# Product-key layer: pairs of token tiles in two stages, or single tiles with sparse and dense products alternating

## The edit

The layer is taken tile by tile. In each of a tile's 8 steps TensorE runs one spread of tile i, an eighth of the outputs of tile i-1 and an eighth of the hidden units of tile i+1, in this order. A hidden product has 128 moving columns in place of 256, and there are twice as many. VectorE no longer has a stage for selection: the selections of the next two tiles are cut into portions (`NEXT_QUOTA`, `LATER_QUOTA`) between the steps of this one. Before the loop less of the first selection is done while the layer's input is normalized (10 portions a tile, not 32), and the layer starts with the hidden units of one tile.

```diff
-NQ, NS = NC // 2, P // SUB
-TURN_FIRST = [4] + [13] * (GROUPS - 1)
-SIMILAR_AT = (12, 13, 14, 15)
-TURN_SECOND = 2
+NQ, NS = 8, P // SUB
+CQ = NC // NQ
+SIMILAR_AT = (2, 3)
+TURN_AT = 5
+NEXT_QUOTA = (24, 24, 6, 6, 200)
+LATER_QUOTA = (0, 0, 0, 0, 0, 24, 24, 24)
...
-            advance(selection, 32)
+            advance(selection, 10)
...
 def keyed_pe(e, m, s):
...
-        for h in range(2):
+        for h in range(CQ):
             for c in range(KD):
-                x = e.matmul(banks[:, b, h * G2:(h + 1) * G2], m.downT[:, c, (2 * q + h) * P:(2 * q + h + 1) * P],
-                             m.xnT[:, c, g * G2:(g + 1) * G2], start=(c == 0), stop=(c == KD - 1))
+                x = e.matmul(banks[:, b, h * P:(h + 1) * P], m.downT[:, c, (CQ * q + h) * P:(CQ * q + h + 1) * P],
+                             m.xnT[:, c, i * P:(i + 1) * P], start=(c == 0), stop=(c == KD - 1))
...
-    for g in range(GROUPS):
-        i0, i1 = 2 * g, 2 * g + 1
-        hidden(g, 0)
-        hidden(g, 1)
-        for q in range(NQ):
-            if g > 0:
-                for n in range(2):
-                    outputs(g - 1, n, q)
-            if 0 < q < NQ - 1:
-                hidden(g, q + 1)
...
-        for step in range(2 * NS):
-            spread(i0 + step // NS, step % NS)
-            if step == TURN_SECOND:
-                turn_over(i1)
-    for n in range(2):
-        for q in range(NQ):
-            outputs(GROUPS - 1, n, q)
+    for q in range(NQ):
+        hidden(0, q)
+    turn_over(0)
+    for i in range(NT):
+        for k in range(NS):
+            spread(i, k)
+            if i > 0:
+                outputs(i - 1, k)
+            if i + 1 < NT:
+                hidden(i + 1, k)
+                if k == TURN_AT:
+                    turn_over(i + 1)
+            if i + 2 < NT and k in SIMILAR_AT:
+                similar_pe(e, m, s, i + 2, SIMILAR_AT.index(k))
+    for q in range(NQ):
+        outputs(NT - 1, q)
...
 def keyed_dve(e, m, s, own, selections):
...
+    for i in range(NT):
+        if i + 1 < NT:
+            rest = rest_parts_dve(e, m, s, own, i + 1)
+        for k in range(NS):
+            weigh(i, k)
+            if k == 0 and i > 1:
+                add_out(i - 2)
+            if k + 2 < NS:
+                spread(i, k + 2)
+            elif i + 1 < NT:
+                advance(rest, 9)
+                spread(i + 1, k + 2 - NS)
+            if k < len(NEXT_QUOTA) and i + 1 < NT:
+                advance(selections[i + 1], NEXT_QUOTA[k])
+            if i + 2 < NT:
+                advance(selections[i + 2], LATER_QUOTA[k])
```

More of the change, by code:

```diff
@@ L1542, in keyed_pe, with outputs, hidden @@
     banks = m.banks
-    def outputs(g, n, q):
+    def outputs(i, q):
         if q == 0:
-            e.wait_ge(s["ld_up"], 16 * SPLIT)
-            e.wait_ge(s["weighed_hid"], NS * (2 * g + n + 1))
-            if g > 0:
-                e.wait_ge(s["out_added"], 2 * (g - 1) + n + 1)
-        for c in (2 * q, 2 * q + 1):
-            x = e.matmul(banks[:, B_OUT + n, 0:D], m.hid[:, c, n * P:(n + 1) * P], m.up[:, c, :],
+            e.wait_ge(s["weighed_hid"], NS * (i + 1))
+            if i == 0:
+                e.wait_ge(s["ld_up"], 16 * SPLIT)
+            if i > 1:
+                e.wait_ge(s["out_added"], i - 1)
+        for c in range(CQ * q, CQ * (q + 1)):
+            x = e.matmul(banks[:, B_OUT + i % 2, 0:D], m.hid[:, c, i % 2 * P:(i % 2 + 1) * P], m.up[:, c, :],
                          start=(c == 0), stop=(c == NC - 1))
-        x.then_inc(s[f"out{n}_done"], 1)
-    def hidden(g, q):
-        k, b = NQ * g + q, B_HID + q % 2
+        x.then_inc(s[f"out{i % 2}_done"], 1)
+    def hidden(i, q):
+        k = NQ * i + q
+        b = B_HID + k % 2
         if k == 0:
@@ L1586, in spread, with gelu @@
         x.then_inc(s["g_done"], 1)
-    for g in range(GROUPS):
-        i0, i1 = 2 * g, 2 * g + 1
-        hidden(g, 0)
-        hidden(g, 1)
-        for q in range(NQ):
-            if g > 0:
-                for n in range(2):
-                    outputs(g - 1, n, q)
-            if 0 < q < NQ - 1:
-                hidden(g, q + 1)
[L1598 to L1602, removed]
-        for step in range(2 * NS):
-            spread(i0 + step // NS, step % NS)
-            if step == TURN_SECOND:
-                turn_over(i1)
-    for n in range(2):
-        for q in range(NQ):
-            outputs(GROUPS - 1, n, q)
+    for q in range(NQ):
[14 more added lines that the diff above has]
+        outputs(NT - 1, q)
 def keyed_act(e, m, s):
     banks = m.banks
-    def gelu(g, q):
-        k = NQ * g + q
+    def gelu(i, q):
+        k, slot = NQ * i + q, slice(i % 2 * P, (i % 2 + 1) * P)
         e.wait_ge(s["hid_done"], k + 1)
[L1618 to L1621, removed]
+        if i > 1:
+            e.wait_ge(s[f"out{i % 2}_done"], NQ * (i // 2 - 1) + q + 1)
+        elif k == 0:
             e.wait_ge(s["mixed"], 2 * NT)
-        e.activation(m.hid[:, 2 * q:2 * q + 2, :].rearrange("p c t -> p (c t)"), banks[:, B_HID + q % 2, :], ACT.Gelu
-                     ).then_inc(s["gelu_done"], 1)
+        e.activation(m.hid[:, CQ * q:CQ * (q + 1), slot], banks[:, B_HID + k % 2, :].rearrange("p (c t) -> p c t", c=CQ),
+                     ACT.Gelu).then_inc(s["gelu_done"], 1)
     def turn_over(i):
@@ L1629, in turn_over, with keyed_dve @@
         if i > 1:
-            e.wait_ge(s["weighed_hid"], NS * (i // 2 * 2))
+            e.wait_ge(s["weighed_hid"], NS * (i - 1))
         e.copy(m.wpart[i % 2][:, 0, :], banks[:, B_TR, 0:P])
         e.copy(m.turn[i % 2].rearrange("p a n -> p (a n)"), banks[:, B_TR, P:3 * P]).then_inc(s["turn_copied"], 1)
[L1634 to L1646, removed]
+    for q in range(NQ):
+        gelu(0, q)
+    turn_over(0)
+    for i in range(NT - 1):
+        for k in range(NS):
+            gelu(i + 1, k)
+            if k == TURN_AT:
+                turn_over(i + 1)
+            if i + 2 < NT and k in SIMILAR_AT:
+                similar_act(e, m, s, i + 2, SIMILAR_AT.index(k))
+def keyed_dve(e, m, s, own, selections):
     banks = m.banks
@@ L1668, in weigh @@
         e.wait_ge(s["g_done"], NS * i + k + 1)
-        e.wait_ge(s["gelu_done"], NQ * (i // 2 + 1))
+        e.wait_ge(s["gelu_done"], NQ * (i + 1))
         e.tensor_tensor(m.hid[:, :, t0:t0 + SUB], m.hid[:, :, t0:t0 + SUB],
@@ L1675, in add_out @@
         e.tensor_tensor(m.x_sb[:, i, :], m.x_sb[:, i, :], banks[:, B_OUT + i % 2, 0:D], ALU.add).then_inc(s["out_added"], 1)
[L1677 to L1706, removed]
+    for kind in selections[0]:
+        if kind == "chain":
+            advance(selections[1], 6)
+    rest = rest_parts_dve(e, m, s, own, 0)
+    for _ in rest:
+        advance(selections[1], 6)
+    for k in range(2):
+        spread(0, k)
+    for i in range(NT):
+        if i + 1 < NT:
+            rest = rest_parts_dve(e, m, s, own, i + 1)
+        for k in range(NS):
+            weigh(i, k)
[10 more added lines that the diff above has]
+                advance(selections[i + 2], LATER_QUOTA[k])
     add_out(NT - 2)
@@ L1768, in dve_program @@
             experts1_dve(e, m, s, dve)
-            selection = select_dve(e, m, s, dve, 0)
-            norms_dve(e, m, s, dve, selection)
-            keyed_dve(e, m, s, dve, selection)
+            selections = [select_dve(e, m, s, dve, i) for i in range(NT)]
+            norms_dve(e, m, s, dve, selections[0])
+            keyed_dve(e, m, s, dve, selections)
         def act_program(e):
```

## The program it belongs to

```python
s1, i1 = jax.lax.top_k(sim[0], 16)
s2, i2 = jax.lax.top_k(sim[1], 16)
all_idx = (i1[..., :, None] * 64 + i2[..., None, :]).reshape(B, T, HEADS, 256)
all_scores = (s1[..., :, None] + s2[..., None, :]).reshape(B, T, HEADS, 256)
final_scores, pk = jax.lax.top_k(all_scores, 16)
final_idx = jnp.take_along_axis(all_idx, pk, axis=-1)      # of 4096 experts
wd = expert_down[final_idx]
wu = expert_up[final_idx]
hidden = jnp.einsum('btd,bthkd->bthk', x_norm, wd)
hidden = gelu(hidden) * relu(final_scores)
out = jnp.einsum('bthk,bthkd->btd', hidden, wu)
```

## The kernel as it stood

| | us |
|---|---|
| median of 3 runs | 1974.21 (1973.74 to 1975.14) |
| profiled execution, its own time | 1970.16 |
| its span in the trace | 1968.9 |
| TensorE busy with matmuls | 1752.3 (89%) |
| VectorE busy | 1280.8 (65%) |
| ScalarE busy | 413.1 (21%) |
| mean granted TensorE clock | 0.821 of 2.4 GHz |

### One profiled run, no edit

How to read it: one execution, slowest core, us unless ns; L and a number is a source line. 1 busy time by engine, 2 the same in 40 slices (tenths; PEclk the granted TensorE clock), 3 DMA queues, 4 the chain that set the end, 5 groups by cost and what they waited for, 6 DMA issues and landing times.

```text
span 1968.9 us, 38953 instructions
## 1 busy us (share of the span) xinstructions
PE 1752.3 (89%) x14224; PEld 1540.9 (78%) x14224; DVE 1280.8 (65%) x5267; ACT 413.1 (21%) x1434; POOL 142.7 (7%) x166
## 2 busy tenths in 40 slices
PE   7877689999954999997279999999999999999989
PEld 3444489999854999987159989798897988979888
DVE  5994511111134333222788999999999999999993
ACT  4884133333230111111230110201101011010100
POOL 0000011111061111101310000000000000000000
PEclk9996589999956999999676886958769597795957
DMA  6000445555364777773420000000000000000000
GB/s 211 12 1 11 155 161 177 197 185 186 123 215 152 258 253 249 252 272 105 134 99 2 2 6 2 1 7 1 7 2 1 7 1 7 2 1 7 1 7 6
DMA packets 90994, 171.18 MB, mean 87 GB/s; under 512 B 7989, under 2 KB 43701, under 8 KB 90422
## 3 DMA queue, kind: packets, MB, share of 16 engines
q1 hardware_dynamic: 83990, 150.07, 22.5%
q0 software_dynamic: 6816, 18.62, 3.1%
HBM read 152.15 MB, written 16.52 MB: 86 GB/s over the span
## 4 chain that ended last, share of the span: by engine, by line
PE 77%; DVE 9%; DMA 2%; issue 2%; POOL 2%; ACT 1%; DVEq 0%; POOLq 0%
PE banks L1584 21%; PE banks L1565 11%; PE banks L1138 11%; PE banks L1551 10%; PE banks L886 7%; PE banks L870 7%; PE banks L1163 3%; PE banks L636 2%; PE banks L1382 1%; DVE ybias L1472 1%; POOL hs L980 1%; DVE ybias L1466 1%; DVE weights L1462 1%; DMA hs<-rows_out,slots 1%; POOL weights L980 1%
## 5 line engine op out<-in xcount | busy, mean ns | idle before, releaser
L1584 PE MATMUL banks<-att 128*128 128x32 bf16 x6144 | 420.8, 250 | 26.2 <-DVE att L1662 26.0
L1584 PEld LDWEIGHTS banks<-att 128*128 128x128 bf16 x6144 | 414.4, 156 | 37.8 <-DVE att L1662 33.1
L1565 PE MATMUL banks<-weights 128*128 128x256 f32 x1024 | 255.3, 398 | 0.8 <-ACT weights L1303 0.8
L1551 PE MATMUL banks<-weights 128*128 128x256 f32 x1024 | 240.6, 382 | 0.0
L1565 PEld LDWEIGHTS banks<-weights 128*128 128x128 f32 x1024 | 205.4, 202 | 32.5 <-issue 2.1
L1551 PEld LDWEIGHTS banks<-weights 128*128 128x128 f32 x1024 | 196.0, 192 | 34.7 <-issue 8.6
L1624 ACT ACTIVATE weights<-banks 128x512 f32<-128x512 f32 x128 | 76.5, 597 | 616.6 <-PE banks L1551 600.9
L1660 DVE TENSOR_TENSOR att<-weights,xg 128x2048 bf16<-128x2048 bf16 x128 | 155.9, 1218 | 0.0
L886 PEld LDWEIGHTS banks<-tokens,weights 128*128 128x128 f32 x1248 | 147.0, 194 | 3.7 <-DVE tokens L905 1.0
L886 PE MATMUL banks<-tokens,weights 128*128 128x128 f32 x1248 | 147.5, 277 | 1.1 <-DVE tokens L905 0.6
L1138 PEld LDWEIGHTS banks<-ht,weights 128*128 128x128 f32 x1248 | 145.4, 192 | 1.9
(11 more groups left out here) (241 smaller groups left out, 2208.0 us busy)
## 6 DMA issues: line engine op xcount, KB each, us to landing
weights<-in_w1T SPq DMA_DIRECT2D x39, 1024.0 KB, 5.1
weights<-in_W SPq DMA_DIRECT2D x39, 1024.0 KB, 6.2
weights<-in_W SPq DMA_DIRECT2D x47, 512.0 KB, 3.8
rows_out<-ys SPq DMA_DIRECT2D x78, 128.0 KB, 1.7
weights<-in_w2T SPq DMA_DIRECT2D x8, 1024.0 KB, 11.5
weights<-in_downT SPq DMA_DIRECT2D x4, 1024.0 KB, 5.3
weights<-in_up SPq DMA_DIRECT2D x4, 1024.0 KB, 7.5
weights<-in_xT SPq DMA_DIRECT2D x4, 512.0 KB, 4.3
```

Source lines behind the costliest of these rows:

```text
L1551: x = e.matmul(banks[:, B_OUT + n, 0:D], m.hid[:, c, n * P:(n + 1) * P], m.up[:, c, :], start=(c == 0), stop=(c == NC - 1))
L1565: x = e.matmul(banks[:, b, h * G2:(h + 1) * G2], m.downT[:, c, (2 * q + h) * P:(2 * q + h + 1) * P], m.xnT[:, c, g * G2:(g + 1) * G2], sta ...
L1584: x = e.matmul(banks[:, B_G + n, t * NC:(t + 1) * NC], m.lo[n][:, :, t], m.hw[n][:, part, :, t], start=(part == 0), stop=(part == 2))
```

## Forecast, written ahead of the run

TensorE was taken to bound the product-key loop, VectorE close behind. 1974 - 26 (joints) - 13 (narrower hidden products) + 25 (new waits) gave about 1960; 64 us of clock loss made it 2025 us, between 1950 and 2110.

## On the chip

New time over old: 1.0066, so slower.

The changed kernel takes 1987.01 us (1985.42 to 1988.88) against 1973.97 us in the same runs: ratio 1.0066, 95% interval 1.0052 to 1.0079. It is slower, by 13 us and not by the 51 us of the forecast, while its mean granted TensorE clock is higher, 0.905 against 0.821.

A forecast was written before the change was run, and what follows sets the result against it.

The forecast's parts named there:

- 26 won at the joints: Product-key loop: TensorE's waits at the joints of the stages, at most about 26 us of idle time to be won.
- 25 new: Some 25 us of new waits, because both engines need nearly equal time per step and are coupled in every step.
- the forecast's sum with the clock kept up: Whole kernel without clock loss: 1974 - 26 - 13, plus some 25 us of new waits, about 1960 us.

## Review

### Why the forecast had the direction right and the size wrong

The main cause of the slowdown is shown: dense fp32 products (hidden units and outputs) that run at half clock directly behind a step's spread, 48 narrow bf16 products of 3.2 us together. In about a quarter of the 128 steps the clock falls as the spread ends, and the dense group behind it takes up to twice its time (outputs 3.46 us in place of 1.80). This loss grew from about 16 us to about 50, more than the change won elsewhere. With the spread cut in halves and the hidden products between them, the work being the same, the clock stays at 1.00 from the third tile to the last but one and the kernel takes 1961.3 us, 0.9% faster than the kernel before and 1.3% below the changed kernel's 1987.0. The new order without the cut took 1976.2 us in one execution and still lost about 43 us at half clock.

- TensorE was said to bound the loop. Right: with three quarters of VectorE's weighting left out, the time stayed at 1983.3 us and VectorE waited 54 us longer.
- The spread was said to gain nothing from a higher clock. Nearly right, and this is why the mean clock misleads: in the changed kernel 48 spread products take 3.18 us at 1.00, and the stage before needed 53 us for 16 such steps at 0.51, 3.3 us each. The clock rose from 0.821 to 0.905 mostly in work that hardly uses it. The Trainium skill, "TensorE: Matmul & The Clock Gate", section "Wait — 56ns, not 53.3ns?", names two floors per matmul that bind small ones whose work in the array is shorter, about 25 ns, and about 62 ns where hardware decoding is off. The measured 3.2 us / 48 = 67 ns, for a product with its weight load, lies near the second; no run here shows which decoding was used, or that this floor is the reason.
- The clock was said to fall in a part of the steps and to cost 64 us, 0.5 us of dense time in each of 128 steps. The mechanism was right; this is the step that failed in size. The 0.5 us was taken from no row, and the sum did not take off what the kernel before already lost in the same way, about 16 us at the ends of its spread stages. The dense products lose about 50 us. The net term is 34 us, not 64.
- Waits were said to change by 1 us (26 won at the joints, 25 new). TensorE's waits in the layer fell from 27 to 15 us, 12 less: after the second tile's weights are turned over it waits for VectorE hardly at all, although both engines are busy for nearly the whole time.
- The hidden products with 128 columns were said to save 13 us, 242 against 255. They do not: at full clock 8 products of 256 columns take 1.73 us and 16 of 128 columns 1.78. The 255.3 us that the forecast started from held time at half clock, and ends of groups that overlap the next work; from start to start the hidden products took 237.5 us before and take 243.7 now. All in all dense groups cost 14 us more at full clock, and the spread 11 us less (407.3 us against 418.0).
- The forecast had nothing for the normalization ahead of the layer. It shrank from 77.9 to 62.6 us, because less selection stands in it. In the kernel before, this part of the change alone shortened it as much and gave nothing (ratio 1.0007): the selection came back as a wait of 14.8 us. In the changed kernel it comes back, as far as can be seen, as part of the 15 us of waits.

Together: +34 - 12 + 3 - 15 = +10 us, where the forecast had +64 - 1 - 13 = +50. From the start of the normalization on, the two traces differ by 24.7 - 15.3 = 9.4 us. The medians differ by 13 us and the two profiled executions by 18.2 us; 8.9 us of the latter lie ahead of the changed code, where the normalization began at 934.4 us and not at 925.5. Four other kernels with the same code up to that point began it at 926.4 to 929.0 us, so at least 5 us of this do not belong to the change; why they arose is open.

That the kernel with the cut spread came out at 1961.3 us, close to the 1960 of the forecast's sum with the clock kept up, is luck: the waits, the hidden products and the normalization were each off by 11 us or more, and it still loses about 18 us at half clock.

### What to carry to other kernels

Before mixing sparse and dense products to keep TensorE's clock up, ask which of them gains from the clock: here the sparse ones hardly did, and only the dense ones' time at half clock counts, before and after. When the stretches of sparse products are kept short between dense ones (1.6 us here, not 3.2), the clock can stay up, as it did in the kernel with the cut spread; the mean granted clock alone does not tell whether that was won. And subtract from a new loss what the old kernel already lost in the same way.

### What the runs showed of the hardware

- A pair of weight load and 32-column bf16 product takes 66 ns at a granted clock of 1.00 (3.18 us for 48) and 68 ns at 0.51 (52.78 us for 771).
- A spread of 3.2 us was followed by a fall of the clock in about a quarter of the steps and not in the others of the same loop, often just as it ended, so that the whole price fell on the dense group behind it (3.46 us against 1.80). With 1.6 us of spread between dense groups no fall came in 660 us.
- A dense group directly behind spread products takes 0.07 to 0.08 us longer than the same group behind a dense one (hidden 1.86 against 1.78, outputs 1.80 against 1.73).
